# A decoder layer on eight cores: the transposes of the ternary activations moved from TensorE to SyncE's transfers

## The chip, the cores and the metric

The kernel runs on the 8 cores of one Trainium2 chip, as one program on every core with different data. Each core has five engines with an instruction stream of its own: TensorE (PE) for matrix products, VectorE (DVE), ScalarE (ACT), GpSimd (POOL) and SyncE (SP), which here only issues transfers. Transfers (DMA) run on 16 engines of the core. PE writes to PSUM, eight banks of 128 x 512 fp32, from which DVE and ACT fetch the results. The metric is the device time in microseconds (us) of the slowest core.

## What is computed

The reference, cut to what matters, for 8192 tokens x 2048:

```python
h = layernorm(x)
q, k, v = split(h @ Wqkv)                    # rmsnorm of q and k over 2048, rope, 16 heads of 128
p = softmax(q k^T / sqrt(128), causal, window of 1024)
x = x + (p v) @ Wo
xq = ternary(layernorm(x), 0.33, 0.5)        # +0.5, -0.5 or 0
x = x + xq @ (ternary(weight, 0.2, 0.6) + rram_variation).T
```

A matrix product on PE needs the dimension that is summed over on the partitions. So the normalised x and the ternary xq, both computed with tokens on partitions, must be transposed before their products.

## The kernel before

Each core computes 1024 tokens, and the keys and values of the 1024 before them too. x comes in 16 tiles of 128 tokens. There are these stages:

1. **Layernorm, transposes and V block 0** (lines 437 to 452 on PE). For tile t, DVE computes the statistics (L737, L742), ACT the root (L638), DVE the reciprocal and the shift (L751, L753), ACT the normalised bf16 tile (L648), PE 16 transposes of 128 x 128 into two PSUM banks (L445), and DVE and ACT one copy each out of them (L745, L642). PE then computes the V group of the tile before (L411), 16 products of 128 x 512. On DVE the copy of tile t-1 stands ahead of the reciprocal of tile t, and on ACT the copy of tile t-1 ahead of the normalisation of tile t.
2. **The other projections** (L420, L411), with the roots and rope beside them, and the ternary FFN weights made on DVE and stored to HBM.
3. **Attention** over 128 steps (one head, 128 queries each).
4. **Wo** (L519): 8 token tiles j x 4 column blocks c, each group 16 products into bank n % 4. DVE adds the residual (L887), takes statistics (L889, L893), gets the root from ACT (L721) and makes two thresholds (L896, L897), and then the ternary tile xq(j) with two instructions (L901, L905) into one of two halves of `stg`. PE transposes xq(j) in 16 instructions (L581, helper `xq_T`), and ACT copies the two banks 5 and 6 into RC (L724, L726), over the queries of the same tokens, which by then have been read.
5. **FFN** (L613): 4 column blocks x 8 token tiles, each group n 16 products into bank n % 4. DVE adds the residual (L914), and SP stores the result from one of two halves of `sq` (L349).

Each engine goes through its own list in order, and semaphores order them between engines. SP's list matters here. At the start it issues bias, two tiles of x, the identity, the ones, the q and k norm weights `qkw` and then `role`, one number, by which a core knows whether it has tokens before its own. PE loads that number (L434) before its first transpose, and it waits there for the transfer. Then SP waits for the third quarter of the first weight block (L270) and issues x tile 2 and the others. At the end it issues FFN weight blocks 0 and 1 (L341, L342), waits for the last Wo group, issues blocks 2 and 3 (L344, L345), and then the 32 stores of y.

GpSimd issues the weight loads of the projections, each block as four transfers that also convert to bf16 (L362); the second block is issued behind the normalisation of tile 12 (L368).

Of the kernel before, what the change touches and what calls it, by code (L numbers as in the profile page):

```python
# [16 lines left out]
NQ = 8  # L17
# [40 lines left out]
def build_nc():  # L58
# [47 lines left out]
    psb = ps.bitcast(BF16)  # L106
# [113 lines left out]
    def sem(name):  # L220
        return nc.alloc_semaphore(name)
# [29 lines left out]
    ff_back = [sem(f"ff_back{i}") for i in range(4)]  # L251
    wo_mm, x2_out, l2_bn, l2_aggr, l2_std, l2_thr, l2_gt, xq_out = (
        sem(n) for n in ("wo_mm", "x2_out", "l2_bn", "l2_aggr", "l2_std", "l2_thr", "l2_gt", "xq_out"))
    xq5_pe, xq6_pe, xqT_out, ff_mm, y_res = (sem(n) for n in ("xq5_pe", "xq6_pe", "xqT_out", "ff_mm", "y_res"))
    y_out = [sem("y_out0"), sem("y_out1")]

    with nc.Block() as block:
# [2 lines left out]
        @block.sync  # L260
        def _(e):
            e.dma_start(out=bias[:], in_=bias_dram.ap()).then_inc(c_in[0], 16)
            e.dma_start(out=xslot(0), in_=x_d[0:128, :]).then_inc(x_in[0], 16)
            e.dma_start(out=ident[:], in_=ident_dram.ap()).then_inc(c_in[1], 16)
            e.dma_start(out=xslot(1), in_=x_d[128:256, :]).then_inc(x_in[1], 16)
            e.dma_start(out=ones[:], in_=ones_dram.ap()).then_inc(c_in[2], 16)
            e.dma_start(out=qkw[:], in_=qkw_d).then_inc(c_in[3], 16)
            e.dma_start(out=role[:], in_=role_d).then_inc(c_in[4], 16)

            e.wait_ge(w_in[0][2], 16)  # L270
            for t in range(2, NT):
                if t >= 4:
                    e.wait_ge(ln_out, t - 3)
                e.dma_start(out=xslot(t), in_=x_d[128 * t:128 * (t + 1), :]).then_inc(x_in[t % 4], 16)
# [65 lines left out]
                e.wait_ge(ff_spill[i], 16 * 8)  # L340
            e.dma_start(out=RW[:, 0:8192], in_=ffhbm[0]).then_inc(ff_back[0], 16)  # L341
            e.dma_start(out=RW[:, 8192:16384], in_=ffhbm[1]).then_inc(ff_back[1], 16)  # L342
            e.wait_ge(wo_mm, 32)
            e.dma_start(out=RB[:, 0:8192], in_=ffhbm[2]).then_inc(ff_back[2], 16)  # L344
            e.dma_start(out=RB[:, 8192:16384], in_=ffhbm[3]).then_inc(ff_back[3], 16)  # L345
# [50 lines left out]
        def _(e):  # L396
# [176 lines left out]
                attention(True)  # L573


            def xq_T(j):
                e.wait_ge(xq_out, j + 1)
                if j >= 1:
                    e.wait_ge(xqT_out, 2 * j)
                for d in range(16):  # L580
                    m = e.transpose(psb[:, 5120 + 128 * d:5120 + 128 * (d + 1)], xq(j)[:, 128 * d:128 * (d + 1)], ident[:])  # L581
                    if d == 7:
                        m.then_inc(xq5_pe, 1)
                m.then_inc(xq6_pe, 1)

            for j in range(NQ):
                if j == 0:
                    e.wait_ge(o_out, 31)
                if j == 4:
                    e.wait_ge(o_out, 32)  # L590
                for c in range(4):
                    n = 4 * j + c
                    if n == 3:
                        e.wait_ge(wo_in[3], 64)
                    if n >= 4:
                        e.wait_ge(x2_out, n - 3)
                    wo_part(n, NH - 1 if n < 3 else 0, NH)
                    if j >= 1 and c == 2:
                        xq_T(j - 1)

            for c in range(4):
                for j in range(NQ):
                    n = NQ * c + j
                    if c == 0:
                        e.wait_ge(xqT_out, 2 * (j + 1))
                    if j == 0:
                        e.wait_ge(ff_back[c], 16)
                    if n < 4:
                        e.wait_ge(x2_out, 29 + n)
                    else:  # L610
                        e.wait_ge(y_res, n - 3)
                    for d in range(16):
                        m = e.matmul(bank(n % 4), qT(d, 128 * j, 128), ffw(c, d), start=(d == 0), stop=(d == 15))  # L613
                    m.then_inc(ff_mm, 1)
                    if n == 3:
                        xq_T(NQ - 1)


        @block.scalar
        def _(e):  # L620
# [98 lines left out]
            for j in range(NQ):  # L719
                e.wait_ge(l2_aggr, j + 1)  # L720
                e.activation(out=std[:, j % 2:j % 2 + 1], in_=mv[:, 2 * (j % 2) + 1:2 * (j % 2) + 2], func=AF.Sqrt,  # L721
                             bias=LN_EPS).then_inc(l2_std, 1)
                e.wait_ge(xq5_pe, j + 1)
                e.copy(rows(RC, 16384, 128 * j, 1024, 8, 128), bankb(5, 1024)).then_inc(xqT_out, 1)  # L724
                e.wait_ge(xq6_pe, j + 1)
                e.copy(rows(RC, 16384, 8192 + 128 * j, 1024, 8, 128), bankb(6, 1024)).then_inc(xqT_out, 1)  # L726


        @block.vector
        def _(e):  # L730
# [150 lines left out]
            for j in range(NQ):  # L881
                b0 = 24 * (j % 2)
                e.wait_ge(xr_in[j], 16)
                for c in range(4):
                    n = 4 * j + c
                    e.wait_ge(wo_mm, n + 1)
                    e.tensor_add(x2(j, 512 * c, 512), bank(n % 4), x2(j, 512 * c, 512)).then_inc(x2_out, 1)  # L887
                    e.wait_ge(x2_out, n + 1)
                    e.bn_stats(out=bnst[:, b0 + 6 * c:b0 + 6 * (c + 1)], in_=x2(j, 512 * c, 512)).then_inc(l2_bn, 1)  # L889
                mn, va = mv[:, 2 * (j % 2):2 * (j % 2) + 1], std[:, j % 2:j % 2 + 1]  # L890
                th, tl = thr[:, 2 * (j % 2):2 * (j % 2) + 1], thr[:, 2 * (j % 2) + 1:2 * (j % 2) + 2]
                e.wait_ge(l2_bn, 4 * (j + 1))
                e.bn_aggr(out=mv[:, 2 * (j % 2):2 * (j % 2) + 2], in_=bnst[:, b0:b0 + 24]).then_inc(l2_aggr, 1)  # L893
                e.wait_ge(l2_std, j + 1)
                e.wait_ge(l2_aggr, j + 1)
                e.scalar_tensor_tensor(th, va, 0.33, mn, ALU.mult, ALU.add).then_inc(l2_thr, 1)  # L896
                e.scalar_tensor_tensor(tl, va, -0.33, mn, ALU.mult, ALU.add).then_inc(l2_thr, 1)  # L897
                e.wait_ge(l2_thr, 2 * (j + 1))
                if j >= 1:
                    e.wait_ge(xq_out, j)  # L900
                e.tensor_single_scalar(sqb[:, 0:2048], x2(j, 0, 2048), th, ALU.is_gt).then_inc(l2_gt, 1)  # L901
                e.wait_ge(l2_gt, j + 1)
                if j >= 2:
                    e.wait_ge(xq6_pe, j - 1)
                e.scalar_tensor_tensor(xq(j), x2(j, 0, 2048), tl, sqb[:, 0:2048], ALU.is_lt, ALU.subtract).then_inc(xq_out, 1)  # L905


# [1 line left out]
            for n in range(32):  # L909
                c, j = divmod(n, NQ)  # L910
                e.wait_ge(ff_mm, n + 1)
                if n >= 2:
                    e.wait_ge(y_out[n % 2], 16 * (n // 2))
                e.scalar_tensor_tensor(sq[:, 512 * (n % 2):512 * (n % 2 + 1)], bank(n % 4), -0.3, x2(j, 512 * c, 512),  # L914
                                       ALU.mult, ALU.add).then_inc(y_res, 1)

    return nc
# [59 lines left out]
```

## Time and profile before

| what | us |
| --- | --- |
| median of 3 runs (lowest, highest) | 1130.36 (1129.52, 1133.57) |
| the profiled execution: its own time | 1127.66 |
| its span on the slowest core, 6 | 1126.1 |
| spans of the 8 cores | 1116.1 to 1126.1 |
| PE busy in the span | 1049.7 (93%) |
| DVE busy | 740.0 (66%) |
| ACT busy | 467.9 (42%) |
| mean granted TensorE clock, cores 0 to 3 and 4 to 7 | 0.991, 0.988 |

The profile records one execution. A span runs from a core's first to its last instruction; the time of the execution is 1.56 us longer than the span of core 6. A group of instructions is named by its line in the kernel. The chain of waits goes back from the last instruction, at each step to what released it. The time that an engine stood idle costs something only where that engine is on the chain.

### The profile page before, as it was taken

What the parts mean: (1) busy time and instruction counts of PE and PEld (TensorE: products, weight loads), DVE (VectorE), ACT (ScalarE), POOL (GpSimd) and SP (SyncE); (2) the same over time, 40 slices, a digit from 0 to 9 for tenths busy, and PEclk for the clock granted to TensorE, in tenths of its full rate; (3) what the DMA queues carried; (4) which work ended last, traced back from release to release, by engine and by line L of the source; (5) the groups of instructions that cost most, each with busy time, mean ns of one, the idle gap of its engine ahead of it and who ended that gap; (6) DMA issues with size and microseconds to landing.
All of it is one profiled execution on the core that took longest, in us unless ns stands there. A gap on an engine that the chain in (4) does not pass through costs nothing.

```text
span 1126.1 us, 20764 instructions; the slowest of 8 cores (1116.1 to 1126.1 us)
## 1 busy us (share of the span) xinstructions
PE 1049.7 (93%) x6924; PEld 555.7 (49%) x6924; DVE 740.0 (66%) x1286; ACT 467.9 (42%) x753; POOL 199.7 (18%) x212
## 2 busy tenths in 40 slices
PE   0998999999999998899999799999999899999998
PEld 0553444444444443344444466666666644444443
DVE  2782454578888775368883599999999666663111
ACT  1783333333333232111111599999999611110000
POOL 0020100000000000000000256666666400000000
PEclk9999999999999998999999799999999999999999
DMA  8988679753958687815101022554235260006222
GB/s 189 281 264 195 122 171 218 170 117 104 219 167 201 202 221 214 189 41 113 38 26 38 2 77 77 132 170 114 40 95 96 40 224 1 1 1 216 83 76 75
DMA packets 40747, 141.25 MB, mean 125 GB/s; under 512 B 5058, under 2 KB 9154, under 8 KB 36674
## 3 DMA queue, kind: packets, MB, share of 16 engines
q1 hardware_dynamic: 30658, 104.23, 28.8%
q0 software_dynamic: 9984, 35.66, 18.8%
q8 instruction: 61, 1.00, 0.4%
q14 instruction: 44, 0.36, 0.1%
HBM read 147.21 MB, written 26.21 MB: 154 GB/s over the span
## 4 chain that ended last, share of the span: by engine, by line
PE 72%; DMA 9%; issue 7%; DVE 6%; ACT 4%; SPq 1%; DVEq 0%; ACTq 0%; POOL 0%; POOLq 0%
PE ps L420 23%; PE ps L411 16%; PE ps L613 10%; PE ps L519 10%; PE ps L543 4%; PE ps L490 3%; DVE RW L864 3%; PE ps L557 3%; DMA RW<-wqkv 2%; DMA RC<-wfT 2%; DMA vhbm<-stg 2%; DMA role_s<-role 2%; ACT RW L710 1%; ACT RC L716 1%; PE ps L445 1%
## 5 line engine op out<-in xcount | busy, mean ns | idle before, releaser
L420 PE MATMUL ps<-RA,RW 128*128 128x512 bf16 x1536 | 337.0, 383 | 10.2 <-ACT sq L679 5.2
L420 PEld LDWEIGHTS ps<-RA,RW 128*128 128x128 bf16 x1536 | 151.1, 98 | 195.6 <-issue 17.6
L411 PE MATMUL ps<-RW,RA 128*128 128x512 bf16 x1024 | 227.4, 383 | 0.0
L864 DVE TENSOR_SCALAR_CACHE_REDUCE RW<-ps 128x1152 f32<-128x1152 f32 x128 | 173.3, 1354 | 36.5 <-PE ps L493 29.7
L411 PEld LDWEIGHTS ps<-RW,RA 128*128 128x128 bf16 x1024 | 100.4, 99 | 120.0 <-issue 4.7
L381 POOL TENSOR_SCALAR RW<-RW,rinv 128x1152 bf16<-128x1152 bf16 x86 | 105.3, 1224 | 180.1 <-DVE rinv L878 179.5
L490 PE MATMUL ps<-RB,RC 128*128 128x512 bf16 (+1 forms) x384 | 110.0, 334 | 20.7 <-DVE RW L864 10.3
L519 PE MATMUL ps<-RB,RC 128*128 128x512 bf16 x512 | 112.3, 379 | 0.0
L710 ACT ACTIVATE RW<-RW,negm 128x1152 bf16<-128x1152 f32 x86 | 108.5, 1262 | 0.0
L809 DVE TENSOR_TENSOR ps<-ps,sq 128x512 f32<-128x512 f32 x90 | 62.6, 696 | 64.9 <-ACT sq L679 64.8
L676 ACT ACTIVATE RB<-ps,qkw_s 128x512 bf16<-128x512 f32 x64 | 44.0, 687 | 139.8 <-PE ps L420 132.3
L362 POOL DMA_DIRECT2D RW<-wqkv x48 | 25.9, 557 | 384.9 <-PE ps L420 319.8
L703 ACT COPY stg<-ps 128x512 bf16<-128x512 bf16 x128 | 75.0, 586 | 20.7 <-PE ps L557 20.1
L519 PEld LDWEIGHTS ps<-RB,RC 128*128 128x128 bf16 x512 | 49.6, 98 | 57.8
L632 ACT CAST stg<-ps 128x512 bf16<-128x512 f32 x48 | 28.0, 586 | 120.0 <-PE ps L411 94.1
L914 DVE SCALAR_TENSOR_TENSOR sq<-ps,RA 128x512 f32<-128x512 f32 x32 | 22.0, 691 | 83.6 <-PE ps L613 72.8
L871 DVE COPY stg<-ps 128x640 bf16<-128x640 bf16 x128 | 62.8, 490 | 14.6 <-PE ps L557 13.6
L543 PE MATMUL ps<-stg,RA 128*128 128x128 bf16 x864 | 63.6, 218 | 6.7 <-ACT RC L716 6.4
L679 ACT ACTIVATE sq<-ps 128x512 f32<-128x512 f32 x96 | 56.6, 590 | 13.5 <-DVE ps L809 13.5
L543 PEld LDWEIGHTS ps<-stg,RA 128*128 128x128 bf16 x864 | 50.0, 97 | 17.4 <-issue 10.2
L557 PE MATMUL ps<-ident,RW 128*128 128x128 bf16 x774 | 58.1, 221 | 0.0
L490 PEld LDWEIGHTS ps<-RB,RC 128*128 128x128 bf16 x384 | 35.2, 99 | 44.6 <-issue 37.0
(98 smaller groups left out, 1171.2 us busy)
## 6 DMA issues: line engine op xcount, KB each, us to landing
RW<-wqkv POOLq DMA_DIRECT2D x48, 512.0 KB, 14.8
RB<-x_all SPq DMA_DIRECT2D x16, 1024.0 KB, 7.4
RB<-wfT SPq DMA_DIRECT2D x24, 512.0 KB, 6.1
RB<-rrT SPq DMA_DIRECT2D x24, 512.0 KB, 7.4
ffhbm<-stg SPq DMA_DIRECT2D x16, 512.0 KB, 8.7
RB<-wo POOLq DMA_DIRECT2D x16, 512.0 KB, 5.4
RA<-x_all SPq DMA_DIRECT2D x8, 1024.0 KB, 9.3
y<-sq SPq DMA_DIRECT2D x32, 256.0 KB, 2.2
```

The source lines that it names most:

```text
L381: e.tensor_scalar(out=prob(n), in0=prob(n), scalar1=rinv[:, n % 2:n % 2 + 1], scalar2=1.0, op0=ALU.mult, op1=ALU.mult).then_inc(p_out, 1)
L411: m = e.matmul(bank(g % 3), xlnT(d, 128 * t, 128), wslot(b)[:, 512 * d:512 * (d + 1)], start=(d == 0), stop=(d == 15))
L420: m = e.matmul(bank(g % 3), wslot(b)[:, 512 * d + 128 * hh:512 * d + 128 * (hh + 1)], xlnT(d, tok, 512), start=(d == 0), stop=(d == 15))
L490: m = e.matmul(ps[:, base + 128 * cut:base + 128 * k1], q_ap(n), kT(HEADS[p], 128 * (j + cut), 128 * (k1 - cut)), start=cut == k0, stop=no ...
L519: m = e.matmul(bank(n % 4), qT(p, 128 * j, 128), RB[:, WOB[c] + 512 * h:WOB[c] + 512 * (h + 1)], start=(p == 0), stop=(p == NH - 1))
L543: m = e.matmul(ps[:, 3584 + 128 * (n % 4):3584 + 128 * (n % 4 + 1)], vtile(h, j + l), pT(n)[:, 128 * l:128 * (l + 1)], start=(l == 0), sto ...
L557: m = e.transpose(psb[:, o:o + 128], prob(n)[:, 128 * l:128 * (l + 1)], ident[:])
L613: m = e.matmul(bank(n % 4), qT(d, 128 * j, 128), ffw(c, d), start=(d == 0), stop=(d == 15))
L703: e.copy(pT(n)[:, 640:1152], bankb(6, 512)).then_inc(t6_out, 1)
L710: e.activation(out=prob(i), in_=sm(i), func=AF.Exp, scale=-1.0, bias=negm[:, i % 4:i % 4 + 1], accum_out=rowsum[:, i % 4:i % 4 + 1]).then_ ...
L864: e.tensor_scalar(out=sm(i), in0=scores(i), scalar1=-1.0, scalar2=None, op0=ALU.mult, op1=ALU.min, accum_out=negm[:, i % 4:i % 4 + 1]).the ...
L871: e.tensor_copy(out=pT(n)[:, 0:640], in_=bankb(5, 640)).then_inc(t5_out, 1)
```

## The change

The 8 x 16 transposes on PE and the 8 x 2 copies on ACT that bring the ternary tiles into their transposed form are taken out. SP issues one transposing transfer for each tile instead, from `stg` to RC, behind FFN weight blocks 0 and 1 and ahead of blocks 2 and 3. Its semaphore is one of two, by the parity of the tile. DVE waits for the transfer of tile j-2 before it writes xq(j). FFN group n goes to bank (n + 4) % 8 rather than n % 4: groups 0 to 3 wait for no bank, 4 to 7 for the last four residual adds of Wo, and later ones for the group eight before them. At the start `role` is issued second, and `qkw` behind x tile 3. The diff:

```diff
+    xq_T = [sem("xq_T0"), sem("xq_T1")]
@@ SyncE, start
             e.dma_start(out=bias[:], in_=bias_dram.ap()).then_inc(c_in[0], 16)
+            e.dma_start(out=role[:], in_=role_d).then_inc(c_in[4], 16)
             e.dma_start(out=xslot(0), in_=x_d[0:128, :]).then_inc(x_in[0], 16)
             e.dma_start(out=ident[:], in_=ident_dram.ap()).then_inc(c_in[1], 16)
             e.dma_start(out=xslot(1), in_=x_d[128:256, :]).then_inc(x_in[1], 16)
             e.dma_start(out=ones[:], in_=ones_dram.ap()).then_inc(c_in[2], 16)
-            e.dma_start(out=qkw[:], in_=qkw_d).then_inc(c_in[3], 16)
-            e.dma_start(out=role[:], in_=role_d).then_inc(c_in[4], 16)
             e.wait_ge(w_in[0][2], 16)
             for t in range(2, NT):
+                if t == 4:
+                    e.dma_start(out=qkw[:], in_=qkw_d).then_inc(c_in[3], 16)
@@ SyncE, end
             e.dma_start(out=RW[:, 8192:16384], in_=ffhbm[1]).then_inc(ff_back[1], 16)
+            for j in range(NQ):
+                e.wait_ge(xq_out, j + 1)
+                e.dma_start_transpose(out=rows(RC, 16384, 128 * j, 1024, 16, 128), in_=xq(j)).then_inc(xq_T[j % 2], 16)
             e.wait_ge(wo_mm, 32)
@@ TensorE, Wo and FFN
-            def xq_T(j):
-                ...
-                for d in range(16):
-                    m = e.transpose(psb[:, 5120 + 128 * d:5120 + 128 * (d + 1)], xq(j)[:, 128 * d:128 * (d + 1)], ident[:])
-                    ...
                     wo_part(n, NH - 1 if n < 3 else 0, NH)
-                    if j >= 1 and c == 2:
-                        xq_T(j - 1)
                     if c == 0:
-                        e.wait_ge(xqT_out, 2 * (j + 1))
+                        e.wait_ge(xq_T[j % 2], 16 * (j // 2 + 1))
                     if j == 0:
                         e.wait_ge(ff_back[c], 16)
-                    if n < 4:
-                        e.wait_ge(x2_out, 29 + n)
-                    else:
-                        e.wait_ge(y_res, n - 3)
+                    if 4 <= n < 8:
+                        e.wait_ge(x2_out, 25 + n)
+                    elif n >= 8:
+                        e.wait_ge(y_res, n - 7)
                     for d in range(16):
-                        m = e.matmul(bank(n % 4), qT(d, 128 * j, 128), ffw(c, d), start=(d == 0), stop=(d == 15))
+                        m = e.matmul(bank((n + 4) % 8), qT(d, 128 * j, 128), ffw(c, d), start=(d == 0), stop=(d == 15))
                     m.then_inc(ff_mm, 1)
-                    if n == 3:
-                        xq_T(NQ - 1)
@@ ScalarE, end
-                e.wait_ge(xq5_pe, j + 1)
-                e.copy(rows(RC, 16384, 128 * j, 1024, 8, 128), bankb(5, 1024)).then_inc(xqT_out, 1)
-                e.wait_ge(xq6_pe, j + 1)
-                e.copy(rows(RC, 16384, 8192 + 128 * j, 1024, 8, 128), bankb(6, 1024)).then_inc(xqT_out, 1)
@@ VectorE, end
                 if j >= 2:
-                    e.wait_ge(xq6_pe, j - 1)
+                    e.wait_ge(xq_T[j % 2], 16 * (j // 2))
```

In PE's list this is the place where Wo ends and the FFN begins, before the change (L519 is Wo, L581 the transposes, L613 the FFN):

```order
L519 MATMUL ps<-RB,RC 128x512 [waits x2_out]
L519 MATMUL ps<-RB,RC 128x512 x15
L581 MATMUL ps<-ident,stg 128x128 [waits xq_out,xqT_out]
L581 MATMUL ps<-ident,stg 128x128 x15
L519 MATMUL ps<-RB,RC 128x512 [waits x2_out]
L519 MATMUL ps<-RB,RC 128x512 x15
L613 MATMUL ps<-RW,RC 128x512 [waits xqT_out,ff_back0,x2_out]
L613 MATMUL ps<-RW,RC 128x512 x15
```

And the same place after it (L525 is Wo, L607 the FFN):

```order
L525 MATMUL ps<-RB,RC 128x512 [waits x2_out]
L525 MATMUL ps<-RB,RC 128x512 x15
L607 MATMUL ps<-RW,RC 128x512 [waits xq_T0,ff_back0]
L607 MATMUL ps<-RW,RC 128x512 x15
L607 MATMUL ps<-RW,RC 128x512 [waits xq_T1]
```

The transposes between the last two Wo groups are gone, and the first FFN groups wait for transfers of SP in place of ACT's copies.

SP's list of transfers at the end, after the change, is this (L348 is new, L350 and L351 were L344 and L345):

```order
L343 DMA RW<-ffhbm 128x8192 [waits ff_spill0,ff_spill1]
L344 DMA RW<-ffhbm 128x8192
L348 DMA_TRANSPOSE RC<-stg 128x16x128 [waits xq_out] x8
L350 DMA RB<-ffhbm 128x8192 [waits wo_mm]
L351 DMA RB<-ffhbm 128x8192
L355 DMA y<-sq 128x512 [waits y_res] x32
```

Before, nothing stood between the second and the fourth of these rows, so that FFN blocks 2 and 3 waited for the last Wo group alone; now they stand behind xq(7) as well.

SP's list at the start, after the change:

```order
L263 DMA bias<-bias_c 128x3
L264 DMA role_s<-role 1x1
L265 DMA RB<-x_all 128x2048
L266 DMA ident<-ident_c 128x128
L267 DMA RB<-x_all 128x2048
L268 DMA ones<-ones_c 128x128
L276 DMA RB<-x_all 128x2048 [waits w_in02]
L276 DMA RB<-x_all 128x2048
L273 DMA qkw_s<-qkw 128x32
```

`role` stood behind `qkw`, and both ahead of the wait for `w_in02`; `role` has moved past two tiles of x and three constants, and `qkw` behind x tiles 2 and 3.

## Rows read from the trace of the kernel before

**Rows 1.** The page: shares of the chain that ended last, by engine.

```profile
PE 72%; DMA 9%; issue 7%; DVE 6%; ACT 4%; SPq 1%; DVEq 0%; ACTq 0%; POOL 0%; POOLq 0%
```

**Rows 2.** The chain of waits, core 6, the end: start us, us, what.

```profile
978.44 13.81 PE ps L519 x64
...
1007.85 3.45 PE ps L519 x16
1011.31 13.81 PE ps L613 x64
1025.12 0.89 PE ps L581 x16
1026.01 96.71 PE ps L613 x448
```

**Rows 3.** Timeline, core 6, 1003 to 1050 us: start us, us, engine, line, instruction.

```profile
1011.75 0.43 SPq L345 DMA_DIRECT2D RB<-ffhbm  x1
...
1015.61 2.35 DVE L905 SCALAR_TENSOR_TENSOR stg<-RA,thr,sq 128x2048 bf16<-128x2048 f32 x1 [0.18 <-DVE sq L901]
...
1028.28 1.33 DVE L914 SCALAR_TENSOR_TENSOR sq<-ps,RA 128x512 f32<-128x512 f32 x2 [8.85 <-DMA y<-sq]
```

**Rows 4.** Transfers on the page: count, KB each, median us to landing.

```profile
RB<-wo POOLq DMA_DIRECT2D x16, 512.0 KB, 5.4
...
y<-sq SPq DMA_DIRECT2D x32, 256.0 KB, 2.2
```

**Rows 5.** Transfers issued from 76 to 111 us, core 6.

```profile
RW<-wqkv POOLq DMA_DIRECT2D x4, 512.0 KB, 21.9
```

**Rows 6.** Transfers issued from 1005 to 1060 us, core 6.

```profile
RB<-ffhbm SPq DMA_DIRECT2D x2, 2048.0 KB, 12.7
```

**Rows 7.** Stretches, core 6: busy PE, PEld, DVE, ACT, POOL; PEclk, DMA share, GB/s.

```profile
20.00:25.00 5.00, 0.00 (x0) 0.00 (x0) 1.95 (x4) 0.20 (x1) 0.00 (x0) 1.00 0.91 158
25.00:30.00 5.00, 1.86 (x16) 1.63 (x16) 0.92 (x3) 2.96 (x2) 0.00 (x0) 1.00 0.92 306
60.00:80.00 20.00, 20.00 (x145) 10.76 (x143) 16.68 (x38) 16.95 (x20) 2.69 (x5) 1.00 0.84 259
80.00:100.00 20.00, 20.00 (x141) 10.62 (x140) 10.13 (x23) 13.72 (x15) 4.31 (x8) 1.00 1.00 232
940.00:960.00 20.00, 20.00 (x106) 9.58 (x105) 14.10 (x19) 2.16 (x4) 0.00 (x0) 1.00 0.00 1
```

**Rows 8.** Timeline, core 6, the start.

```profile
13.91 2.09 ACT L648 ACTIVATE RB<-RB,nmr,rs 128x2048 bf16<-128x2048 f32 x1 [0.63 <-DVE nmr L753]
19.21 2.47 DVE L737 BATCH_NORM_STATS2 bnst<-RB 128x6 f32<-128x512 f32 x4 [5.40 <-DMA RB<-x_all]
...
25.08 1.86 PE L445 MATMUL ps<-ident,RB 128*128 128x128 bf16 x16 [25.08 <-DMA role_s<-role]
...
27.95 2.09 ACT L648 ACTIVATE RB<-RB,nmr,rs 128x2048 bf16<-128x2048 f32 x1
30.08 2.47 DVE L737 BATCH_NORM_STATS2 bnst<-RB 128x6 f32<-128x512 f32 x4 [2.86 <-DMA RB<-x_all]
...
30.30 1.86 PE L445 MATMUL ps<-ident,RB 128*128 128x128 bf16 x16 [3.35 <-ACT RB L648]
...
31.95 5.46 PE L411 MATMUL ps<-RW,RA 128*128 128x512 bf16 x16
...
34.08 2.10 ACT L648 ACTIVATE RB<-RB,nmr,rs 128x2048 bf16<-128x2048 f32 x1
...
37.25 1.06 PE L445 MATMUL ps<-ident,RB 128*128 128x128 bf16 x16
...
38.14 3.62 PE L411 MATMUL ps<-RW,RA 128*128 128x512 bf16 x16
```

**Rows 9.** Timeline, core 0, PE's third tile.

```profile
36.57 1.05 PE L445 MATMUL ps<-ident,RB 128*128 128x128 bf16 x16 [0.51 <-ACT RB L648]
```

**Rows 10.** The chain of waits, core 6, from 83 us.

```profile
83.17 27.58 DMA RW<-wqkv
```

More of the change, by code:

```diff
@@ L253, in build_nc @@
         sem(n) for n in ("wo_mm", "x2_out", "l2_bn", "l2_aggr", "l2_std", "l2_thr", "l2_gt", "xq_out"))
-    xq5_pe, xq6_pe, xqT_out, ff_mm, y_res = (sem(n) for n in ("xq5_pe", "xq6_pe", "xqT_out", "ff_mm", "y_res"))
+    ff_mm, y_res = sem("ff_mm"), sem("y_res")
+    xq_T = [sem("xq_T0"), sem("xq_T1")]
     y_out = [sem("y_out0"), sem("y_out1")]
@@ L573, in _ @@
                 attention(True)
-            def xq_T(j):
-                e.wait_ge(xq_out, j + 1)
-                if j >= 1:
-                    e.wait_ge(xqT_out, 2 * j)
-                for d in range(16):
-                    m = e.transpose(psb[:, 5120 + 128 * d:5120 + 128 * (d + 1)], xq(j)[:, 128 * d:128 * (d + 1)], ident[:])
-                    if d == 7:
-                        m.then_inc(xq5_pe, 1)
-                m.then_inc(xq6_pe, 1)
             for j in range(NQ):
@@ L913, in _ @@
                     e.wait_ge(y_out[n % 2], 16 * (n // 2))
-                e.scalar_tensor_tensor(sq[:, 512 * (n % 2):512 * (n % 2 + 1)], bank(n % 4), -0.3, x2(j, 512 * c, 512),
+                e.scalar_tensor_tensor(sq[:, 512 * (n % 2):512 * (n % 2 + 1)], bank((n + 4) % 8), -0.3, x2(j, 512 * c, 512),
                                        ALU.mult, ALU.add).then_inc(y_res, 1)
```

## The prediction

> **What bounds the kernel now.** I read the page first: PE makes up 72% of the chain that ended last [rows 1], so time taken from PE counts where PE has no idle time, and nowhere else. Then the chain, in order of time, at the end of the program, because seven of the eight removed transposes lie in Wo and the last in the FFN. It holds nothing but PE: 13.81 us of Wo products for 64 (four groups of 3.45), 0.89 us for 16 transposes, and so on; the FFN begins at 1011.31, its fourth group ends at 1025.12, the last transposes follow, and 28 groups run without a break to 1122.7 [rows 2]. Then the timeline around the end of Wo, for what DVE and SP do there [rows 3], the transfers' times to landing [rows 4 to 6] and stretches for what the transfer engines carry [rows 7]. Last the timeline of the start, where `role` holds PE until 25.08 [rows 8].
>
> **The end: what leaves PE.** 8 x 0.89 = 7.1 us of transposes, each read from the chain between products that follow without a gap [rows 2]. All of it is on the path. ACT's 16 copies were beside other work and save nothing by themselves. The product groups keep their 3.45 us.
>
> **The end: what takes its place.** Eight transfers of 128 x 2048 bf16, 512 KB each. The trace has no transposing transfer, so I bound its time L by rows. From below: 2.2 us for a store of 256 KB. From above: 21.9 us, the median of the first-stage weight loads, also 512 KB, in a stretch where the transfer engines are full. Nearest in size, with the transfer engines mostly free: 5.4 us for a load of 512 KB of Wo [rows 4, 5]. I take 5.4, since in the stretch of 940 to 960 us, where most of the transposing falls, the transfer engines carry nothing (share 0.00) [rows 7].
>
> How much L can be before PE waits? Times from the start of the FFN, F. In the profile xq(7) is complete at 1015.61 + 2.35 = 1017.96, which is F + 6.65 [rows 2, 3]. FFN group 7 is the first to read tile 7 and starts at F + 7 x 3.45 = F + 24.15. So the last transfer has 17.5 us. The eight stand in one queue and their inputs come 13.81 us apart: if they queue up, 8 L must fit into 7 x 13.81 + 17.5 = 114.2 us, so L up to 14.3 us is hidden. At 5.4 nothing queues, and DVE's new wait for tile j-2, 27.6 us old when it is asked for, costs nothing; behind that wait would stand the residual adds that free Wo's banks.
>
> SP's list has a second effect. FFN blocks 2 and 3 were issued at 1011.4 and 1011.75, 0.4 us into the FFN; the median to landing of the two is 12.7, and the first stores of y lay behind them in the queue, so that DVE's third FFN add waited 8.85 us, to 1028.28, which is F + 17.0 [rows 3, 6]. Now the blocks wait for xq(7) and move to about F + 6.7, so the third add moves to F + 23.3 + L at most (6.3 later, plus the transfer ahead in the queue). With four banks, group 6, due at F + 20.7, would need that add and would stop some 3 us or more. With eight banks it is group 10 that needs it, due at F + 34.5; the add takes 0.7, so L up to about 10.5 us is free here too. From there DVE catches up: an add and a store of 2.2 us [rows 4] take two halves of `sq` in turn, under 2 us a group against PE's 3.45. Block 2 is needed at F + 55.2 and costs nothing. This is what the eight banks are worth: no gain of their own, since PE did not wait for a bank before, but the cover for the later loads.
>
> Here the Trainium skill speaks twice and not with one voice. "Advanced Engine Details and Errata", section "X-Bar Transpose (TRN2)", says that transposing transfers reach 350 to 400 GB/s; by that figure a tile would take some 1.4 us, an estimate, and all is hidden with room to spare. "VectorE: DVE Perf Modes", section "The three transpose paths", gives 1309 ns for one 128 x 128 block by DMA against 390 on TensorE; if sixteen blocks took sixteen times that, an estimate of 20.9 us, the queue would not keep up. No row here has such a transfer; this second rule is the rival below.
>
> **The start.** `role` landed late because it stood behind everything else; PE's first transposes could have gone when tile 0 was normalised, 13.91 + 2.09 = 16.0, not 25.08 [rows 8]. But the gain is not 9 us. Follow what is late next. Tile 1 lands at 19.21; statistics 2.47, then some 0.6 for the aggregate and the root. DVE's copy, its reciprocal and ACT's copy no longer wait for PE, so ACT normalises tile 1 from about 24.0 to 26.1 instead of 27.95 to 30.04. The transposes of tile 1 then begin at about 26.3 instead of 30.30, and the first V group at 28 instead of 31.95. The third tile is bound by its own transfer: x tile 2 lands at 30.08, DVE waited 2.86 us for exactly that, and its normalisation ends at 34.08 + 2.10 = 36.18 whatever PE does [rows 8]. PE began tile 2 at 37.25 because the V group had just ended; core 0 began at 36.57 and had itself waited 0.51 us for ACT [rows 9]. So on core 6 the start gives 37.25 - 36.4 = 0.85 us, on core 0 nothing, until tile 2 comes earlier.
>
> It comes somewhat earlier, because `qkw` no longer stands ahead of it. Between 20 and 30 us the transfer engines are busy 0.91 to 0.92 of the time [rows 7], so the most that can be won is the idle 8 or 9% of the 8 us between the issue and the landing of tile 2, about 0.7 us. Bounds: 0 if the weights of the first block take that share, 0.7 if x does. I take 0.7, since the weights' fourth quarter is not needed before 31. That makes the start 1.5 us on core 6, 0.7 on core 0.
>
> From there PE repeats transposes and a V group per tile without a gap to 80 us, and the second weight block, issued behind tile 12, takes 27.58 us to 110.75, the first wait of the chain behind the start [rows 10]. The transfer engines have slack until then (0.84 from 60 to 80) and are full after (1.00) [rows 7], so the block starts earlier by as much as tile 12 and lands earlier by as much. Later loads are all issued behind PE's or DVE's progress, so the shift is carried to the end. Moving `qkw` costs nothing: ACT needs it only when the first stage has ended, long after 80 us. `role` ahead of tile 0 costs one issue of SP on tile 0, which has room of some us now, and none on tile 2, whose issue waits for the weights.
>
> **Sum.** 7.1 + 1.5 = 8.6 us. From the profiled execution's 1127.66 that is 1119.1; that execution was 2.7 us under the median, and so I apply it to the median: 1130.36 - 8.6 = 1121.8 us.
>
> **Rivals.**
> - *The transfers do not keep up* (the other side). Mechanism: L over 14.3 us, the queue of transposes ends last, and PE stands still before FFN group 7. It makes the kernel slower from 8 L = 114.2 + 8.6, L = 15.4 us. At the upper row, 21.9: 175.2 - 114.2 = 61.0 us more, 1182.8 us. For it: the trace has 512 KB transfers that take this long, and a transposed write in pieces of 256 bytes could be slow. Against it: those were in full traffic, and the engines are empty here. The Trainium skill's figure ("VectorE: DVE Perf Modes", "The three transpose paths") would give 1175 by the same sum with 20.9, an estimate.
> - *The start gives more.* If x tile 2 is not the bound (its transfer speeds up as the queue ahead empties), all 5.2 us between PE's first and second transposes could be won: 7.1 + 5.2 = 12.3, 1118.1 us. For: the chain lays 19 us on `role`. Against: DVE's wait for tile 2.
> - *The start gives nothing or loses.* PE's first work after a long idle stretch is slow, at a granted clock that reads 1.00, the 2.4 GHz level: 16 transposes take 1.86 against 1.06, a V group 5.46 against 3.62 [rows 7, 8]. After the change the first V group ends at about 33.5 and PE then idles some 2 us for tile 2. If the next transposes and group are slow again, that is 0.80 + 1.84 = 2.6 against the 1.5: 7.1 - 1.1 = 6.0, 1124.4 us. For: the gap is new. Against: core 0 paused 0.51 us there without harm.
> - *The change does not do what it says*: PE finds another wait in Wo or FFN that the transposes had covered. Between two transposes PE has no idle time at all, and DVE is busy 14.1 of 20 us [rows 7], so there is little room for it; no change, 1130.
>
> **Chances.** Forecast 0.72; transfers too slow 0.06; start gives more 0.07; start gives nothing or loses 0.12; no change 0.03. A change of less than 0.5%, 5.7 us, is about what a measurement cannot tell from none; that bound is at 1124.7. The forecast and the larger start lie clear of it, the lost start lies on it. Faster 0.81, within 0.5% 0.12, slower 0.07. Range 1117 to 1126.5: it takes in both start rivals and the spread of the runs, and leaves out the slow transfers.
>
> **What would show it.** In the profile after: no transposes in the chain behind attention, and Wo's and the FFN's groups at 3.45 us without a gap from the end of attention to the end; eight transposing transfers with a time to landing under 10 us; DVE's third FFN add about 6 us later against the FFN's start than before, with no wait of PE for it; at the start PE's first transposes near 16.5, the second near 26.3, the third near 35.7, and DVE's wait for x tile 2 longer, not gone. A wait of PE in FFN groups 1 to 7 for a transfer, or on DVE in its second ternary instruction, would make the first part wrong. PE's third transposes at or after 37.2 would make the second wrong.

## The result, and the profile after

| | before | changed |
| --- | --- | --- |
| median of six runs, us | 1131.96 | 1123.62 (1120.63 to 1126.64) |
| ratio, 95% interval | | 0.9929 (0.9899 to 0.9958) |
| the same in two later comparisons | | 0.9909 (0.9892 to 0.9926), 0.9933 (0.9913 to 0.9954) |
| profiled execution, its slowest span | 1127.66, 1126.1 | 1123.99, 1122.4 (core 4) |
| PE busy, ACT busy in the span | 1049.7, 467.9 | 1042.0, 452.5 |

Some executions of either kernel run slower on some cores; the medians count them, the ratios leave them out. The mean of the three ratios is 0.9924, 8.6 us of 1131, with an uncertainty of some 1.5 us. The forecast was 8.6 us, 0.9924 of 1130.36; that both are the same to the last digit is luck, since the three comparisons by themselves give 8.0, 10.3 and 7.6 us. The profiled executions differ by only 3.7 us: the one of before lay under its median, and the slowest core is another one each time. PE is busy for 7.7 us less.

At the end of the program the forecast can be read off. The chain of waits, core 4, changed kernel (start us, us, what; L525 is Wo, L607 the FFN):

```profile
907.74 100.79 PE ps L525 x467
1008.53 110.52 PE ps L607 x512
```

From the last step of attention to the last FFN group PE does products and nothing else, without a gap. The FFN's 32 groups take 110.52 us, 3.45 each; before, they took 13.81 + 0.89 + 96.71 = 111.41 [rows 2]. Wo likewise has 13.81 us per token tile where it had 14.70.

The transposing transfers, core 4, the line by itself (duration of the instruction on SP's queue in ns; time to landing in us), and a stretch of 4 us in which there is nothing else for the transfer engines (columns as in [rows 7]; the third number from the end is the granted clock, 1.00 being 2.4 GHz):

```profile
L348 SPq DMA_TRANSPOSE RC<-stg x8: 1476/1810/7880, 920.0 to 1015.3; - x8
...
DMA to landing us min/median/max: 4.2/4.3/11.4
```

```profile
960.00:964.00 4.00, 4.00 (x20) 1.86 (x19) 2.77 (x5) 0.00 (x0) 0.00 (x0) 1.00 0.70 131
```

A tile of 512 KB lands 4.3 us after its issue and keeps the 16 engines busy for some 0.70 x 4 = 2.8 us of that. PE works beside it at full pace. The first of the eight took 11.4 us (8.4 to 13.0 on the eight cores): it stands behind FFN blocks 0 and 1 in the queue, and in the 4 us around its issue the 16 engines are busy for a share of 0.99.

The end of the first wait of DVE for a store of y, timeline, core 4:

```profile
1015.36 1.29 DVE L902 SCALAR_TENSOR_TENSOR sq<-ps,RA 128x512 f32<-128x512 f32 x2 [0.17 <-DVE stg L893]
1016.83 1.24 SPq L350 DMA_DIRECT2D RB<-ffhbm  x1
...
1034.11 1.29 DVE L902 SCALAR_TENSOR_TENSOR sq<-ps,RA 128x512 f32<-128x512 f32 x2 [17.46 <-DMA y<-sq]
```

The FFN begins at 1008.53 here, so the third add is at F + 25.6, where it was F + 17.0 [rows 3]; the wait has doubled from 8.85 to 17.46 us, and PE does not notice it.

The start is the other half. Timeline, core 4, changed kernel:

```profile
1.56 2.27 POOL L368 DMA_DIRECT2D RW<-wqkv  x4 [0.86 <-POOLq L59]
1.94 0.36 SPq L265 DMA_DIRECT2D RB<-x_all  x1
...
12.81 2.47 DVE L725 BATCH_NORM_STATS2 bnst<-RB 128x6 f32<-128x512 f32 x4 [12.81 <-DMA RB<-x_all]
...
20.09 1.86 PE L451 MATMUL ps<-ident,RB 128*128 128x128 bf16 x16 [20.09 <-ACT RB L640]
...
29.35 1.87 PE L451 MATMUL ps<-ident,RB 128*128 128x128 bf16 x16 [7.40 <-ACT RB L640]
31.02 4.19 PE L417 MATMUL ps<-RW,RA 128*128 128x512 bf16 x16
31.17 2.47 DVE L725 BATCH_NORM_STATS2 bnst<-RB 128x6 f32<-128x512 f32 x4 [4.38 <-DMA RB<-x_all]
...
37.51 1.05 PE L451 MATMUL ps<-ident,RB 128*128 128x128 bf16 x16 [2.31 <-ACT RB L640]
```

PE no longer waits for `role`, but its first transposes begin at 20.09, not at 16.5, and the second at 29.35, not at 26.3: x tile 0 landed at 12.81, some 4 us later than before. On every core it was so. The third transposes begin at 37.51, against 37.25 in [rows 8] on core 6. One execution is a poor witness, so here are the means over the eight cores of all the profiles (us; "tile 0" is the begin of DVE's first statistics, the others PE's transposes of tiles 0 to 3):

| kernel | tile 0 | 1st | 2nd | 3rd | 4th |
| --- | --- | --- | --- | --- | --- |
| before | 8.3 | 24.6 | 29.8 | 36.7 | 41.1 |
| before, once more | 8.7 | 25.0 | 30.2 | 37.2 | 41.6 |
| changed, old start | 8.4 | 25.4 | 30.6 | 37.7 | 42.1 |
| changed | 12.6 | 19.9 | 29.2 | 36.9 | 41.3 |
| changed, second | 12.7 | 20.0 | 29.4 | 36.9 | 41.3 |
| changed, third | 12.2 | 19.5 | 29.1 | 36.7 | 41.1 |
| role third | 8.5 | 15.8 | 26.0 | 36.6 | 42.3 |
| weights later | 8.3 | 15.6 | 21.5 | 36.6 | 43.3 |
| x first | 7.5 | 14.7 | 20.0 | 35.0 | 41.3 |
| x first, warm | 7.3 | 14.6 | 19.8 | 34.7 | 40.5 |
| x tile 2 first | 7.3 | 14.6 | 19.8 | 29.1 | 38.8 |

The first three rows have the old start: their fourth transposes are at 41.1 to 42.1, and those of the changed kernel at 41.1 to 41.3.

### The profile page after: what moved, and what is told of

It is laid out like the page before. It is cut to its first block, busy times and chain, and to the rows that moved or that the text cites. A ratio compares the mean times of both kernels' runs of the same rounds, so it can differ in the third digit from the quotient of the medians.

```text
span 1122.4 us, 20473 instructions; the slowest of 8 cores (1108.5 to 1122.4 us)
## 1 busy us (share of the span) xinstructions
PE 1042.0 (93%) x6796; PEld 548.1 (49%) x6796; DVE 739.6 (66%) x1286; ACT 452.5 (40%) x737; POOL 200.0 (18%) x212
## 4 chain that ended last, share of the span: by engine, by line
PE 70%; DMA 10%; issue 7%; DVE 6%; ACT 4%; DVEq 0%; SPq 0%; POOL 0%; ACTq 0%; POOLq 0%
PE ps L426 23%; PE ps L417 16%; PE ps L607 10%; PE ps L525 10%; DMA RW<-wqkv 4%; PE ps L549 4%; PE ps L496 3%; DVE RW L852 3%; PE ps L563 3%; DMA RC<-rrT 2%; DMA vhbm<-stg 2%; ACT RW L702 1%; ACT RC L708 1%; DVE tmp L751 1%; PE ps L451 1%
## 5 line engine op out<-in xcount | busy, mean ns | idle before, releaser
L852 DVE TENSOR_SCALAR_CACHE_REDUCE RW<-ps 128x1152 f32<-128x1152 f32 x128 | 173.2, 1353 | 36.7 <-PE ps L499 29.8
L496 PE MATMUL ps<-RB,RC 128*128 128x512 bf16 (+1 forms) x384 | 109.6, 333 | 21.3 <-DVE RW L852 10.3
L525 PE MATMUL ps<-RB,RC 128*128 128x512 bf16 x512 | 111.2, 379 | 0.0
L525 PEld LDWEIGHTS ps<-RB,RC 128*128 128x128 bf16 x512 | 49.9, 98 | 59.5
L859 DVE COPY stg<-ps 128x640 bf16<-128x640 bf16 x128 | 62.7, 490 | 14.6 <-PE ps L563 13.6
```

Of the source, the lines that this page charges most:

```text
L496: m = e.matmul(ps[:, base + 128 * cut:base + 128 * k1], q_ap(n), kT(HEADS[p], 128 * (j + cut), 128 * (k1 - cut)), start=cut == k0, stop=no ...
L525: m = e.matmul(bank(n % 4), qT(p, 128 * j, 128), RB[:, WOB[c] + 512 * h:WOB[c] + 512 * (h + 1)], start=(p == 0), stop=(p == NH - 1))
L852: e.tensor_scalar(out=sm(i), in0=scores(i), scalar1=-1.0, scalar2=None, op0=ALU.mult, op1=ALU.min, accum_out=negm[:, i % 4:i % 4 + 1]).the ...
L859: e.tensor_copy(out=pT(n)[:, 0:640], in_=bankb(5, 640)).then_inc(t5_out, 1)
```

## The experiments

Theory after the result: the end gives the 7.1 us of TensorE time; the start gives about nothing, since tile 2 is as late as before. Rivals: the start gives the forecast 1.5 us; or part of the gain belongs to ScalarE or the banks. All ratios are to the kernel before on the same chip.

**The changed kernel once more**, twice, beside the runs of two of the three series.

> The changed kernel once more, on the chip and beside the runs of the next three, as their measure. Theory (all of the gain is the 7.1 us of transposes that left TensorE, the start gave nothing): 7 us under the kernel before, ratio 0.9937. Rival (the start gave the forecast 1.5 us as well): 8.6 us under it, ratio 0.9924. In the profile x tile 0 lands near 12.6 us on every core, against 8.3 before the change.

> The changed kernel on this call's chip, the measure for the next two. About 7 to 10 us under the kernel before, as in the first two comparisons.

Measured 1121.17 us, ratio 0.9909, and 1122.75 us, 0.9933 (0.9913 to 0.9954). The first speaks for more than 7.1 us, the second for 7.6.

**The kernel before, one more profiled execution.**

> The kernel before, one look at its start beside the profiles of the changed one. Theory (the new start moves TensorE's third and fourth transposes by less than 1 us): the mean over the cores of the third near 36.7 to 37.7 and of the fourth near 41.1 to 42.1, against 36.9 and 41.3 in the changed kernel. Rival (the new start gives the forecast 1.5 us): both 1.5 us later than in the changed kernel.

1129.05 us. Third and fourth transposes at 37.2 and 41.6, 0.5 us behind those of the changed kernel's third profile and less behind the others (table): the forecast 1.5 us are not there.

**The change without its start.**

```diff
             e.dma_start(out=bias[:], in_=bias_dram.ap()).then_inc(c_in[0], 16)
-            e.dma_start(out=role[:], in_=role_d).then_inc(c_in[4], 16)
...
             e.dma_start(out=ones[:], in_=ones_dram.ap()).then_inc(c_in[2], 16)
+            e.dma_start(out=qkw[:], in_=qkw_d).then_inc(c_in[3], 16)
+            e.dma_start(out=role[:], in_=role_d).then_inc(c_in[4], 16)
...
-                if t == 4:
-                    e.dma_start(out=qkw[:], in_=qkw_d).then_inc(c_in[3], 16)
```

> The changed kernel with the start of the kernel before: role and qkw behind the constants. Theory (the new start is worth nothing): the same time as the changed kernel within 1 us. Rival of the forecast (the new start is worth 1.5 us): 1.5 us above it. Second rival (the later x tile 0 costs something that is carried on): about 1 us below it. In the profile x tile 0 lands near 8.4 us, TensorE's first transposes begin near 24.5 and its third near 36.7, the mean over the cores of both versions.

1124.72 us, ratio 0.9939 (0.9920 to 0.9958): 6.9 us by the end of the program alone, as its 7.1 us of transposes say. The changed kernel beside it had 0.9909 (0.9892 to 0.9926). Both are ratios to the same runs, so their difference, 3.4 us, is that between two sets of six runs. The two sets do not overlap: 1122.74 to 1127.47 us with the old start, 1119.78 to 1121.68 with the new. This series taken alone puts the start at some 3 us, give or take 2, and not at nothing; the table of starts shows 0.8 us of it between the two profiles.

**The transposes' time given back to PE.**

```diff
                     wo_part(n, NH - 1 if n < 3 else 0, NH)
+                    if c == 2:
+                        for d in range(16):
+                            e.transpose(psb[:, 5120 + 128 * d:5120 + 128 * (d + 1)], ident[:], ident[:])
```

> The changed kernel with 16 transposes of the identity into banks 5 and 6 put into each of the eight token tiles of Wo, which nobody reads; it is work added and nothing else. Theory (the gain is TensorE's time and nothing else): 7.1 us above the changed kernel, so level with the kernel before. Rival (part of the gain came from ScalarE's 16 copies that went, or from the eight banks): less than 7.1 us above it, by that part.

1128.97 us, ratio 0.9984 (0.9967 to 1.0002); against the changed kernel's 0.9909 that is 0.0075, 8.5 us, with about 2 us of uncertainty on each side. In the chain, core 4, each of the eight takes what it took before the change, and the FFN its 110.52 us:

```profile
999.53 0.89 PE ps L596 x16
1000.42 13.81 PE ps L525 x64
1014.24 0.89 PE ps L596 x16
1015.13 3.45 PE ps L525 x16
1018.58 110.52 PE ps L610 x512
```

The 7.1 us fit. The rival wanted less than 7.1 us, and there is no sign of it: ScalarE's copies and the banks have no share that this run can tell from nothing. What is left between this version and the kernel before, 1.8 us (-0.2 to 3.7), is the new start and whatever else differs.

**Four banks.**

```diff
-                    if 4 <= n < 8:
-                        e.wait_ge(x2_out, 25 + n)
-                    elif n >= 8:
-                        e.wait_ge(y_res, n - 7)
+                    if n < 4:
+                        e.wait_ge(x2_out, 29 + n)
+                    else:
+                        e.wait_ge(y_res, n - 3)
...
-                        m = e.matmul(bank((n + 4) % 8), qT(d, 128 * j, 128), ffw(c, d), start=(d == 0), stop=(d == 15))
+                        m = e.matmul(bank(n % 4), qT(d, 128 * j, 128), ffw(c, d), start=(d == 0), stop=(d == 15))
```

DVE's adds read the same banks.

> The changed kernel with the FFN groups in four banks again (bank n % 4, each group waiting for the residual add four groups before it). Theory of the prediction: FFN blocks 2 and 3 stand behind the last ternary tile, the stores of y behind them, so VectorE's third FFN add comes near F + 25.5 (F is the start of the FFN; it was measured there in the changed kernel), and group 6, due at F + 20.7, waits for it: TensorE stands 25.5 + 0.7 - 20.7 = 5.5 us, and some more where the next adds come in pairs, so 5 to 8 us above the changed kernel. Rival (the banks cover nothing, as TensorE never waited for a bank before): the same time as the changed kernel.

1129.68 us, ratio 1.0002 (0.9991 to 1.0013): the whole gain is gone. Timeline, core 5, then stretches of the same core (busy PE, PEld, DVE, ACT, POOL; PEclk; DMA share; GB/s):

```profile
1006.62 20.88 PE L607 MATMUL ps<-RW,RC 128*128 128x512 bf16 x96
...
1032.14 1.44 DVE L902 SCALAR_TENSOR_TENSOR sq<-ps,RA 128x512 f32<-128x512 f32 x2 [17.23 <-DMA y<-sq]
1032.97 32.29 PE L607 MATMUL ps<-RW,RC 128*128 128x512 bf16 x138 [5.47 <-DVE sq L902]
```

```profile
1027.50:1033.00 5.50, 0.03 (x2) 0.06 (x2) 0.80 (x2) 0.00 (x0) 0.00 (x0) 0.81 0.73 283
1033.00:1035.00 2.00, 2.00 (x5) 0.69 (x6) 0.58 (x1) 0.00 (x0) 0.00 (x0) 0.50 0.60 223
1035.00:1037.00 2.00, 2.00 (x6) 0.76 (x5) 1.38 (x2) 0.00 (x0) 0.00 (x0) 0.50 0.11 41
...
1039.00:1041.00 2.00, 2.00 (x11) 0.94 (x10) 0.69 (x1) 0.00 (x0) 0.00 (x0) 1.00 0.19 66
```

PE does six groups (96 products) and stands 5.47 us for the third add, which comes at F + 25.5: the step as predicted, and its price as expected before the run. The idle time has a second price. The granted clock falls to 0.50, the 1.2 GHz level, and in the next 4 us PE does 11 products where it does 18.5 at 0.216 us each: 7.5 x 0.216 = 1.6 us. Together 7.1 us; by the ratios it is 8.8 against the changed kernel's mean of 0.9924, with some 2 us of uncertainty. That 7.1 is also the transposes' time is a coincidence.

**Each transpose four times.**

```diff
             for j in range(NQ):
                 e.wait_ge(xq_out, j + 1)
-                e.dma_start_transpose(...).then_inc(xq_T[j % 2], 16)
+                for r in range(4):
+                    if j or r:
+                        e.wait_ge(...)                    # the last one has landed
+                    e.dma_start_transpose(...).then_inc(xq_T[j % 2], 16)
```

The counts that PE and DVE wait for are four times as high.

> The changed kernel with each of the eight transposing transfers made four times in a row, each waiting for the landing of the last. Theory (a queue of transposes is hidden up to 14.3 us a tile, above that each us costs 8): with 4.3 us to landing and 0.1 to 0.2 from a landing to the next issue a tile takes 4 x 4.4 = 17.6, and the time rises by 8 x 17.6 - 114.2 = 26.6 us, as a wait of TensorE before FFN group 7 and the groups just before it. Rival (the transfers slow Wo's products, or the y stores behind them bind first): a rise over 32 us, or TensorE's wait in group 10 or later. Second rival (transposes back to back overlap less or more than one alone, so that 4.3 us is mostly fixed cost of one): a rise off by more than 6 us either way.

1165.79 us, ratio 1.0333 (1.0315 to 1.0352), 46 us above the changed kernel's mean ratio, where 26.6 were expected. A miss of 19 us, on the side of both rivals, and the profile says of what. Chain, core 5 (start us, us, what):

```profile
915.53 13.25 DMA RC<-stg
928.84 4.31 DMA RC<-stg
933.21 4.31 DMA RC<-stg
```

PE's timeline of the same core (L528 is Wo, L610 the FFN):

```profile
980.22 15.56 PE L528 MATMUL ps<-RB,RC 128*128 128x512 bf16 x64 [3.56 <-DVE RA L878]
998.60 13.97 PE L528 MATMUL ps<-RB,RC 128*128 128x512 bf16 x64 [2.82 <-DVE RA L878]
1012.41 17.43 PE L610 MATMUL ps<-RW,RC 128*128 128x512 bf16 x80
1031.42 3.61 PE L610 MATMUL ps<-RW,RC 128*128 128x512 bf16 x16 [1.58 <-DMA RC<-stg]
1048.92 4.98 PE L610 MATMUL ps<-RW,RC 128*128 128x512 bf16 x16 [13.89 <-DMA RC<-stg]
1066.43 13.36 PE L610 MATMUL ps<-RW,RC 128*128 128x512 bf16 x48 [12.53 <-DMA RC<-stg]
1081.97 22.57 PE L610 MATMUL ps<-RW,RC 128*128 128x512 bf16 x96 [2.18 <-DVE sq L905]
```

A repeated transfer takes 4.38 us from issue to issue, 17.5 a tile, as assumed. But the first of the queue took 13.25 behind the FFN blocks, 8.9 more: 26.6 + 8.9 = 35.5. PE's waits up to group 7 are 3.56 + 2.82 + 1.58 + 13.89 + 12.53 = 34.4 us; the first two are the predicted path through DVE, which waits for the transfer of tile j-2 and frees Wo's banks late. Then 2.2 us for the adds behind the late y stores. The rest is the clock again: behind four of the six waits 64 products take 15.56 us, 16 take 4.98, 48 take 13.36 and 96 take 22.57, where at 0.216 us each with 0.16 for the last's end they take 14.0, 3.6, 10.5 and 20.9; together 7.5. The granted clock goes down with them, also behind the wait of only 2.18 us:

```profile
1080.00:1082.00 2.00, 0.03 (x1) 0.06 (x2) 0.87 (x2) 0.00 (x0) 0.00 (x0) 1.00 0.15 58
1082.00:1084.00 2.00, 2.00 (x6) 0.72 (x7) 0.44 (x1) 0.00 (x0) 0.00 (x0) 0.61 0.65 244
```

The sum, 34.4 + 2.2 + 7.5 = 44.1, is close to the measured 46. So the queue accounts for most of it. Of the rivals, the late y stores are there with 2.2 us, in front of group 10; that a transfer in a row of them takes another time than one alone is not: most took 4.29 to 4.38 us. The limit up to which a transpose is hidden is lower than 14.3 us: (114.2 - 8.9) / 8 = 13.2 us by the same sum, an estimate from this run's 8.9.

**role third**: x tile 0 ahead of `role`.

```diff
             e.dma_start(out=bias[:], in_=bias_dram.ap()).then_inc(c_in[0], 16)
-            e.dma_start(out=role[:], in_=role_d).then_inc(c_in[4], 16)
             e.dma_start(out=xslot(0), in_=x_d[0:128, :]).then_inc(x_in[0], 16)
+            e.dma_start(out=role[:], in_=role_d).then_inc(c_in[4], 16)
```

> The changed kernel with x tile 0 issued ahead of role (bias, x tile 0, role, identity, x tile 1, ones). Theory (x tile 0 lost 4 us because it was issued behind the first weight transfer of GpSimd and not because TensorE gained anything): x tile 0 lands near 8.4 again, role still near 10, the first transposes near 16.5 and the second near 26 instead of 29.3; the third follow x tile 2 and begin near 36, so the time falls by 0.5 to 1 us at most. Rival (role itself, a transfer of 4 bytes, disturbs the queue wherever it stands): x tile 1 lands late, near 23, in place of x tile 0, and nothing is won.

1127.23 us, ratio 0.9935 (0.9910 to 0.9961); no gain on the changed kernel. Tile 0 is at 8.5 again, the first transposes at 15.8, the second at 26.0, just where my working of the start had put them, and the third at 36.6. But the fourth are at 42.3, 5.7 us behind the third in the mean and not 4.4. Timeline and stretches, core 1:

```profile
28.45 4.63 PE L417 MATMUL ps<-RW,RA 128*128 128x512 bf16 x16
37.04 1.63 PE L451 MATMUL ps<-ident,RB 128*128 128x128 bf16 x16 [3.95 <-ACT RB L640]
38.46 4.75 PE L417 MATMUL ps<-RW,RA 128*128 128x512 bf16 x16
43.04 1.06 PE L451 MATMUL ps<-ident,RB 128*128 128x128 bf16 x16
```

```profile
34.00:37.00 3.00, 0.00 (x0) 0.00 (x0) 2.81 (x7) 3.00 (x3) 0.00 (x0) 1.00 0.99 303
37.00:38.00 1.00, 0.96 (x12) 0.99 (x13) 0.35 (x2) 0.46 (x2) 0.17 (x1) 0.67 0.95 385
38.00:39.00 1.00, 1.00 (x9) 0.72 (x7) 0.89 (x4) 0.24 (x1) 0.39 (x1) 0.50 0.97 287
...
41.00:43.00 2.00, 2.00 (x11) 0.88 (x9) 0.63 (x2) 0.76 (x1) 0.00 (x0) 1.00 0.96 389
```

PE stood 3.95 us for tile 2 and the clock fell to 0.50 just as it went on: 1.63 and 4.75 us for what takes 1.06 and 3.62. This is the rival "gives nothing or loses" of the prediction, in a kernel in which the first V group ends as early as I had assumed; it costs 1.7 us and not the 2.6 that I gave, and the clock reads 0.50 and not 1.00 as in the rows it was taken from. On six of the eight cores PE stood 3.94 us or more and paid; on cores 0 and 2 it stood 3.00 and 3.01 us, and the fourth transposes followed 4.4 us behind the third. In the changed kernel PE idles 2.31 us there on core 4, and the clock stays at 1.00.

**weights later**: GpSimd's first load waits for the bias constant (`e.wait_ge(c_in[0], 16)` ahead of it).

> The changed kernel with GpSimd's first weight load waiting until the bias constant has landed (about 3.2 us), so that role is ahead of x tile 0 and both are ahead of the weights. Theory (x tile 0 came 4 us late because the weights got into the transfer engines first): x tile 0 lands at 8 us or sooner. Rival (role ahead of it makes it late): it stays near 12.6.

Tile 0 at 8.3 with `role` still ahead of it. So the 4 us are not `role`'s: with `role` ahead, x tile 0 is issued at 1.94, behind GpSimd's first weight transfer at 1.56, and without it at 1.47, ahead of it. 1123.17 us in one run, too few to say anything of its time; fourth transposes at 43.3, 6.7 behind the third.

**Three versions meant to beat both**, each with x tile 0 first and GpSimd's first load behind its landing (`e.wait_ge(x_in[0], 16)`). In "x first" SP waits for the second quarter of the weights, not the third, before tile 2. "Warm" adds to it 16 products behind the first V group that nobody reads. In "x tile 2 first" tile 2 waits for no weights, and tile 3 for the third quarter.

> A version meant to beat both: the changed kernel with x tile 0 first in SyncE's list, then bias, identity, role and x tile 1; GpSimd's first weight load waits for the landing of x tile 0; SyncE issues x tile 2 when the second quarter of the weights has landed, not the third. Theory (the start is bound by the order in which 7 MB land, and x tile 2 is the last of them to be needed by a long chain): x tile 0 lands near 6, tile 1 near 12, tile 2 near 28 instead of 30.5; TensorE's third transposes begin near 34, some 2.5 us earlier; if TensorE's idle time ahead of them is 4 us or more its granted clock falls to the 1.2 GHz level for about 5 us, as seen in the run with role third, and 1.7 us of it are given back; net 1 to 3 us under the changed kernel. Rival (the total of the bytes decides, the order does not): the third transposes stay near 36.8, and the time stays or rises.

> The run with x first, with 16 products of 128 x 512 behind the first V group that nobody reads, so that TensorE idles less ahead of its third transposes. Theory (the idle time ahead of them makes the granted clock fall, and that costs 1.7 us): third transposes at 34 to 36 as in the run with x first, the fourth 4.4 us behind them instead of 6.2, granted clock 1.00 between them, time 1.5 us under the run with x first and under the changed kernel. Rival (what is won there is lost in the transfers of the second weight block): the same time as the changed kernel although the fourth transposes come 2 us earlier.

> A version meant to beat both: x tile 0 first and the weights behind its landing, as in the run with x first, and x tile 2 issued right behind tile 1, without a wait for the weights; tile 3 waits for the third quarter of the weights. Theory (the long chain behind x tile 2 sets the third transposes, the first V group needs the weights and has slack): tile 2 lands near 20, the weights near 29, the first V group ends near 30 and the third transposes follow it at once, 6 us earlier than in the changed kernel; the fourth then waits for tile 3 (lands near 31.5) and begins near 37.8, 3.5 us earlier; time 2 to 3.5 us under the changed kernel. Rival (the total of the bytes decides): the weights land later by what tile 2 takes, the fourth transposes stay near 41, and nothing is won.

1121.97, 1122.06 and 1120.88 us; ratios 0.9945 (0.9926 to 0.9964), 0.9937 (0.9918 to 0.9955) and 0.9928 (0.9915 to 0.9941), against 0.9933 for the changed kernel beside the last two. None beats it by more than the noise. "x first" has no run of the changed kernel beside it. "x tile 2 first" brings the third transposes to 29.1, nearly 8 us early, and the fourth to 38.8. Then the same thing happens; core 6:

```profile
28.93 1.06 PE L453 MATMUL ps<-ident,RB 128*128 128x128 bf16 x16
...
38.95 1.86 PE L453 MATMUL ps<-ident,RB 128*128 128x128 bf16 x16 [5.51 <-ACT RB L642]
40.61 4.66 PE L419 MATMUL ps<-RW,RA 128*128 128x512 bf16 x16
45.10 1.06 PE L453 MATMUL ps<-ident,RB 128*128 128x128 bf16 x16
```

PE idles 5.51 us for tile 3, restarts at the lower clock, and the fifth transposes are at 44.9, the mean over the cores, where the changed kernel has 45.5 and "x first" 45.7. "Warm" helped on three of eight cores (0, 1 and 3: PE stood 2.64 to 3.16 us, the fourth 4.4 us behind the third); on the others it stood 3.33 to 3.96 us, and the fourth came 6.0 us or more behind. Its fifth transposes are at 44.9 as well.

## Why the prediction was right, and where it was not

**The end: right in every step.** 7.1 us of transposes, 6.9 measured for the end alone. L was put at 5.4 and is 4.3. The third FFN add was put at F + 23.3 + L at most, 27.6 with the measured L, and came at F + 25.6 with no wait of PE for it. The claim that eight banks gain nothing but cover the later loads holds: four banks lose all of it, 5.47 us by the wait I named and 1.6 by the clock, which I had not added.

**The slow transfers: the queue right, the price too low.** At 17.5 us a tile the sum gave 26.6 us, and 46 were measured. It left out that the first transpose stands behind the FFN blocks (8.9), the late y stores (2.2) and the clock (7.5). The threshold of 14.3 us comes down to 13.2 for the first of these. The Trainium skill's two rules, "Advanced Engine Details and Errata", section "X-Bar Transpose (TRN2)", and "VectorE: DVE Perf Modes", section "The three transpose paths", would have 1.4 us and, scaled by sixteen, 20.9 us for a tile, both estimates. The trace has 4.3 to landing, 2.8 of it busy. So neither comes out: even the busy time is twice the first, and the second is nearly five times too long. The Trainium skill's 1309 ns for one block cannot be multiplied by the blocks of one transfer.

**The start: the size not settled, the way wrong.** The step that failed is "`role` ahead of tile 0 costs one issue of SP on tile 0, which has room of some us now, and none on tile 2". It cost 4 us on tile 0, because that one issue let GpSimd's weights in first. So PE's first two transposes came 3.5 and 3 us later than I worked out. The third were forecast at 35.7 on core 6, and its three profiles have 36.89 to 37.38. Tile 2 did not come 0.7 us earlier: in the means its statistics begin at 30.2 to 30.6, against 30.0 to 30.6 in the three old starts. In place of the forecast 1.5 us, the fourth transposes come 0.4 us earlier by the means of the profiles (41.6 in the three old starts, 41.2 in the three of the changed kernel; 0.2 later to 0.8 earlier, taken pair by pair). What the timed runs say of the start is wider. Three ratios of the changed kernel average 0.9924, the one without the new start is 0.9939: 1.7 us with an uncertainty of some 2.5. The one series that has both beside each other gives 3.4. Whether the start gives 0 or 3 us stays open.

The profiles show where the doubt sits. PE's last wait for the second weight block ends, as a mean over the eight cores, at 108.1, 109.1 and 111.6 us in the three profiles with the old start and at 109.3, 107.9 and 109.0 in the three of the changed kernel. The 111.6 is the version with the old start alone; it begins like the kernel before and is 2.5 to 3.5 us later here, so that a landing which differs by 3 us without a known cause can make or hide a start of 1.5. From there to the end of the span it is 1012.1 and 1013.1 us in the kernel before, 1006.4, 1005.5 and 1006.5 in the changed one and 1007.9 with the old start: without the start, the end's part of the gain is 6.5 us in the mean from the kernel before to the changed one, and 4.7 by the one profile with the old start.

**The granted clock: a rival that was right elsewhere.** I gave 0.12 to the case that the new idle stretch ahead of tile 2 makes PE slow. In the changed kernel the late tile 0 put the first V group late as well, which kept that stretch at 0 to 2.3 us on all cores, and on core 4 the third transposes took 1.05 us, no more than those behind them; that was luck and not part of the forecast. In every version that got PE to work earlier, the stretch was longer, and most cores paid.

## What to carry to other kernels

When PE has no idle time, work moved from it to idle transfer engines pays its full duration; then follow everything that stands behind the new transfers in their queue, up to the last buffer that a late store holds, and buy cover for it in the same change. Before a wait is removed at the start of a program, ask what is late next: here 9 us of waiting for one number hid two tiles of x that are late by themselves, and PE's fourth tile came 0.4 us earlier. Earlier is not better when PE only gets a longer pause: a pause of 4 us ahead of a tile cost at least as much in clock as the earlier start had brought. And a forecast of 1.5 us should be held against what the loads behind it do by themselves, here 3 us.

## What was not expected of the hardware

- Which of two queues issues first at the start decides by 4 us when a 1 MB tile lands: 8.3 to 8.7 us when x is issued at 1.47 us and the weights at 1.56, 12.2 to 12.7 when x is issued at 1.94, and 8.3 again when x is issued at 1.94 but the weights at 3.3 to 3.5.
- A transposing transfer within SBUF of 128 x 2048 bf16 lands in 4.3 us (4.29 to 4.38 in most of the 32 transfers of the run with four) and holds SP for 1.8 us, the first of them for 7.9, issued while the two FFN blocks ahead of it were still under way.
- After idle stretches of 3.95, 5.47 and 5.51 us the granted clock was 0.50 when PE went on or within 1 us, and back at 1.00 some 4 to 6 us later, at a price of 1.6 to 1.8 us; after 2.31 us it stayed at 1.00. Over all cores of the versions with an early start, the next transposes came 4.4 to 4.6 us later after pauses of 3.16 us or less and 5.7 us or more later after 3.33 us or more. The length of the pause does not decide alone: in the run with four transposes the clock fell behind 2.18 us, where PE had stood 12.53 us shortly before.
